# Attention scores as fp32 products in 32-row strips, eight in one run, in an attention and expert kernel

### What is the reference?

```python
q = x.reshape(B, T, H, d) * scale
k = cond_k.reshape(B, S, H, d) * scale
v = cond_v.reshape(B, S, H, d)
scores = jnp.einsum('bthd,bshd->bhts', q, k)
w = jax.nn.softmax(scores.astype(jnp.float32), axis=-1).astype(scores.dtype)
out = jnp.einsum('bhts,bshd->bthd', w, v).reshape(B, T, W)
return out @ w_proj.T + b_proj
```

### What was edited?

The keys are laid out with their zeros by the host, in fp32 and without parts, and come by one transfer into one of two tiles. The queries are transposed as two squares instead of eight. One block's scores are eight fp32 products over 32 rows each, in four row strips that write four PSUM banks; they stand in one run behind all transposes of the last block. The ring has seven uses a step instead of eight. On GpSimd the wait for `place_done` stands ahead of the row number and the two shifts. The diff, cut to its core:

```diff
-RING = (("p0", 0), ("p1", 0), ("q_a", -1), ("q_b", -1), ("n", 3), ("p2", 0), ("p3", 0), ("o", 1))
+RING = (("p0", 0), ("p1", 0), ("q", -1), ("n", 3), ("p2", 0), ("p3", 0), ("o", 1))
...
-            xn = sb("xn", [P, D], F32, a)
-            q_parts = [sb(f"q_parts{i}", [P, H, 2, 2, DH], F32, a) for i in range(2)]
-            q_t = sb("q_t", [P, PAIRS, P], F32R, a)
-            k_raw = [sb(f"k_raw{i}", [P, PAIRS, P], F32, a) for i in range(2)]
-            k_parts = [sb(f"k_parts{i}", [P, PAIRS, P], F32R, a) for i in range(2)]
-            k_t = sb("k_t", [P, PAIRS, 2, P], F32R, a)
+            xn = [sb(f"xn{i}", [P, KC, D // KC], F32, a) for i in range(2)]
+            q_t = sb("q_t", [P, KC, P], F32, a)
+            k_t = [sb(f"k_t{i}", [P, KC, 2, P], F32, a) for i in range(2)]
...
-                        sp.wait_ge(k_split, s.item(-1) + 1)
-                        for h in range(2):
-                            sp.dma_start(k_t[64 * h:64 * h + 64, :, h, :].bitcast(F32), k_parts[p][64 * h:64 * h + 64, :, :].bitcast(F32)).then_inc(k_ready, 16)
-
...
-                    if s.has(-4):
-                        p = s.side(-4)
-                        if s.has(-4, 2):
-                            sp.wait_ge(k_split, s.item(-4) - 1)
-                        for h in range(2):
-                            sp.dma_start(k_raw[p][64 * h:64 * h + 64, :, :],
-                                         spread(ctx_heads[bass.ds(s.item(-4), 1), h].rearrange("b d j s -> (b d) (j s)"), 0, 4)
-                                         ).then_inc(k_in[p], 16)
+                    if s.has(-2):
+                        p = s.side(-2)
+                        if s.has(-2, 2):
+                            sp.wait_ge(scores_done, s.item(-2) - 1)
+                        sp.dma_start(k_t[p][:, :, :, :].rearrange("p c h s -> p (c h s)"),
+                                     keys[bass.ds(s.item(-2), 1)].rearrange("b p k -> (b p) k")).then_inc(k_in[p], 16)
...
                             pool.wait_ge(row_out[r], 16 * s.turn(3, 4))
                         else:
                             pool.wait_ge(number_set, 6 + r)
+                    if s.has(5):
+                        pool.wait_ge(number_set, NUMBERS + s.item(5) + 1)
+                        pool.wait_ge(place_done, s.item(5) + 1)
+                    if s.has(3):
                         pool.tensor_tensor(row[r][:, D:D + 1], row[r][:, D:D + 1], const("round"), ALU.add).then_inc(number_set, 1)
 
                         pool.tensor_scalar(nm2[p][:, :], mv2[p][:, 0:1], rs2[p][:, 0:1], -1.0, ALU.mult, ALU.mult).then_inc(shift2, 1)
                     if s.has(-3):
                         pool.tensor_scalar(nm1[q][:, :], mv1[q][:, 0:1], rs1[q][:, 0:1], -1.0, ALU.mult, ALU.mult).then_inc(shift1, 1)
-                    if s.has(-2):
-                        p = s.side(-2)
-                        pool.wait_ge(k_neg, s.item(-2) + 1)
-                        pool.tensor_tensor(k_parts[p][:, :, :], k_raw[p][:, :, :], k_parts[p][:, :, :].bitcast(F32), ALU.add
-                                           ).then_inc(k_split, 1)
-                    if s.has(-2):
-                        p = s.side(-2)
-                        pool.wait_ge(norm1, s.item(-2) + 1)
-                        lo = [q_parts[p][:, :, c, 1, :] for c in range(2)]
-                        hi = [q_parts[p][:, :, c, 0, :] for c in range(2)]
-                        x_heads = xn[:, :].rearrange("p (h d) -> p h d", h=H)
-                        pool.tensor_tensor(lo[0], x_heads, hi[0], ALU.subtract).then_inc(q_lo, 1)
-                    if s.has(5):
-                        pool.wait_ge(number_set, NUMBERS + s.item(5) + 1)
-                        pool.wait_ge(place_done, s.item(5) + 1)
-                    if s.has(-2):
-                        pool.tensor_tensor(lo[1], x_heads, hi[1], ALU.subtract).then_inc(q_lo, 1)
                     if s.has(5):
                         r = s.side(5, 4)
                         pool.indirect_dma_start(
...
                     if s.has(-1):
-                        for n, name in enumerate(("q_a", "q_b")):
-                            read_ring(s, name, q_t[:, 4 * n:4 * n + 4, :], ACT.Copy)
-                    if s.has(-3):
-                        p, r = s.side(-3), s.side(-3, 4)
-                        act.wait_ge(shift1, s.item(-3) + 1)
-                        act.activation(q_parts[p][:, :, :, 0, :].bitcast(F32R),
-                                       spread(x_sb[r][:, :].rearrange("p (h d) -> p h d", h=H), 2, 2),
-                                       ACT.Identity, bias=nm1[p][:, 0:1], scale=rs1[p][:, 0:1])
+                        read_ring(s, "q", q_t[:, :, :], ACT.Copy)
...
                         p, r = s.side(-3), s.side(-3, 4)
-                        if s.has(-3, 1):
-                            act.wait_ge(q_lo, 2 * s.item(-3))
-                        act.activation(xn[:, :], x_sb[r][:, :], ACT.Identity, bias=nm1[p][:, 0:1], scale=rs1[p][:, 0:1]).then_inc(norm1, 1)
-                    if s.has(-3):
-                        p = s.side(-3)
-                        act.wait_ge(k_in[p], 32 * (s.turn(-3) + 1))
-                        if s.has(-3, 2):
-                            act.wait_ge(k_ready, 32 * (s.item(-3) - 1))
-                        act.activation(k_parts[p][:, :, :], k_raw[p][:, :, :], ACT.Copy, scale=const("minus_hi")).then_inc(k_neg, 1)
+                        act.wait_ge(shift1, s.item(-3) + 1)
+                        act.activation(xn[p][:, :, :].rearrange("p c (i e) -> p i c e", i=STRIPS),
+                                       x_sb[r][:, :].rearrange("p (i c e) -> p i c e", i=STRIPS, c=KC),
+                                       ACT.Identity, bias=nm1[p][:, 0:1], scale=rs1[p][:, 0:1]).then_inc(norm1, 1)
...
-                def scores(s, half):
-
-                    for j in range(PAIRS // 2):
-                        pair = PAIRS // 2 * half + j
-                        last = pe.matmul(psum_s[half][:, 2 * j:2 * j + 2, :], q_t[:, pair, :], k_t[:, pair, :, :],
-                                         start=True, stop=True)
-                    last.then_inc(scores_done[half], 1)
+                def scores(s):
+
+                    p = s.side(-1)
+                    for c in range(KC):
+                        for i in range(STRIPS):
+                            rows, at = slice(STRIP * i, STRIP * i + STRIP), 4 * (i % 2) + 2 * c
+                            last = pe.matmul(psum_s[i // 2][:, at:at + 2, :], q_t[rows, c, :], k_t[p][rows, c, :, :], start=True, stop=True)
+                    last.then_inc(scores_done, 1)
 
...
-                        pe.wait_ge(q_lo, 2 * (s.item(-1) + 1))
-                        parts = q_parts[s.side(-1)][:, :, :, :, :].rearrange("p (j h) c s d -> p j (h c s d)", h=2)
-                        transposes(s, "q_a", [parts[:, j, :] for j in range(4)])
-                        transposes(s, "q_b", [parts[:, j, :] for j in range(4, 8)])
+                        pe.wait_ge(norm1, s.item(-1) + 1)
+                        transposes(s, "q", [xn[s.side(-1)][:, c, :] for c in range(KC)])
...
-                    if s.has(-1):
-                        pe.wait_ge(ring_read, s.ring("q_b") + 1)
-                        pe.wait_ge(k_ready, 32 * (s.item(-1) + 1))
-                        scores(s, 0)
                     if s.has(0):
                         pe.wait_ge(shifted_done[1], s.item(0) + 1)
                         for n in range(2, 4):
                             transposes(s, f"p{n}", [shifted[1][:, 4 * n - 8 + j, :] for j in range(4)])
                     if s.has(-1):
-                        scores(s, 1)
+                        pe.wait_ge(ring_read, s.ring("q") + 1)
+                        pe.wait_ge(k_in[s.side(-1)], 16 * (s.turn(-1) + 1))
+                        scores(s)
...
                     b = s.item(0)
-                    dve.wait_ge(scores_done[half], b + 1)
+                    dve.wait_ge(scores_done, b + 1)
                     dve.tensor_reduce(smax[:, 8 * half:8 * half + 8], psum_s[half][:, :, :], AX.X, ALU.max).then_inc(row_max, 1)
...
 
-    heads = ctx.reshape(NB, P, PAIRS, 2, DH).transpose(0, 3, 4, 2, 1)
+    heads = ctx.reshape(NB, P, STRIPS, KC, 2, DH).transpose(0, 2, 4, 5, 3, 1)
+    keys = np.zeros((NB, STRIPS, 2, DH, KC, 2, P), ctx.dtype)
+    for h in range(2):
+        keys[:, :, h, :, :, h, :] = heads[:, :, h]
     w1 = np.asarray(L0_ffn_W1).transpose(0, 2, 1).reshape(E, 2, P, F)
...
-        "ctx_heads": heads,
+        "keys": keys.reshape(NB, P, KC * 2 * P),
```

More of the change, by code:

```diff
@@ L27 @@
 KC = D // P
+STRIPS = 4
+STRIP = P // STRIPS
 FC = F // P
@@ L49 @@
 for _name, _n in (("ident", P), ("before", P), ("region", E), ("taken_first", E), ("count_back", E), ("expert", E),
-                  ("full_rows", TOK // P), ("tile", TILES), ("tile_row", TILES), ("minus_hi", 1), ("lane", 1), ("power", 1), ("round", 1),
```

(13 more changed lines are left out.)

### What did one profiled run look like?

The page is one execution under the profiler, slowest core; times in us unless marked ns, Lnnn a source line. Parts: engine busy times, 40 slices in busy tenths (PEclk is TensorE's granted clock), DMA queues, the critical chain, the costliest instruction groups (busy, mean ns, idle before and its releaser), DMA issues.

```text
span 717.2 us, 15259 instructions
## 1 busy us (share of the span) xinstructions
PE 572.1 (80%) x4607; PEld 507.4 (71%) x4608; DVE 396.8 (55%) x1158; ACT 330.0 (46%) x768; POOL 276.7 (39%) x380
## 2 busy tenths in 40 slices
PE   0267876786877687787689539999999999999996
PEld 0256765674665565666577338999999999999995
DVE  4256765675776676676679454444444444444430
ACT  2256655574755574565666204242424333333331
POOL 3535463755554654464644311212121212121221
PEclk9998988998988997898989859999999999999999
DMA  4566667767756766776756041111010111101000
GB/s 123 116 187 184 190 168 174 187 189 177 179 160 178 194 158 158 177 180 180 177 161 194 32 160 32 45 32 45 28 43 30 34 40 31 44 25 42 30 11 1
DMA packets 68190, 80.61 MB, mean 112 GB/s; under 512 B 6077, under 2 KB 57792, under 8 KB 68032
## 3 DMA queue, kind: packets, MB, share of 16 engines
q1 hardware_dynamic: 63200, 70.58, 37.4%
q0 software_dynamic: 3408, 8.66, 3.4%
q10 hardware_dynamic: 1552, 1.00, 0.5%
HBM read 53.52 MB, written 10.82 MB: 90 GB/s over the span
## 4 chain that ended last, share of the span: by engine, by line
PE 55%; DMA 34%; SPq 5%; issue 2%; DVE 1%; POOL 1%; ACT 1%; ACTq 0%; POOLq 0%; DVEq 0%
DMA k_t<-k_parts 32%; PE scores L819 20%; PE sums L809 19%; PE scores L445 7%; PE transfer L438 7%; SPq L276 3%; SPq L269 2%; PE transfer L794 1%; DMA b_sb<-in_b_cols 1%; DMA routed<-row,spot_i 0%; PE sums L463 0%; PE sums L518 0%; PE sums L453 0%; POOL k_parts L343 0%; DMA t_in<-routed 0%
## 5 line engine op out<-in xcount | busy, mean ns | idle before, releaser
L779 ACT ACTIVATE hid<-scores,b_now 128x128 f32<-128x128 f32 x312 | 88.8, 368 | 178.7 <-PE scores L819 178.7
L819 PEld LDWEIGHTS scores<-t_nt,w_now 128*128 128x128 f32 x1248 | 146.7, 193 | 2.8 <-ACT t_nt L770 0.9
L819 PE MATMUL scores<-t_nt,w_now 128*128 128x128 f32 x1248 | 147.1, 277 | 0.5 <-ACT t_nt L770 0.5
L809 PE MATMUL sums<-w_sb,hid 128*128 x624 | 141.3, 380 | 0.9 <-ACT hid L779 0.9
L343 POOL TENSOR_TENSOR k_parts<-k_raw,k_parts 128x1024 fp32r<-128x1024 f32 x32 | 75.7, 2366 | 135.1 <-ACT k_parts L422 135.0
L809 PEld LDWEIGHTS sums<-w_sb,hid 128*128 128x128 f32 x624 | 115.6, 190 | 15.1 <-issue 1.1
L557 DVE TENSOR_REDUCE smax<-scores 128x8 f32<-128x1024 f32 x64 | 78.2, 1221 | 76.5 <-PE scores L445 75.8
L382 ACT ACTIVATE p_t<-transfer 128x512 f32<-128x512 f32 x128 | 70.9, 592 | 106.5 <-PE transfer L438 106.3
L445 PE MATMUL scores<-k_t,q_t 128*128 128x256 f32 x256 | 59.8, 370 | 70.6 <-DMA k_t<-k_parts 70.6
L752 POOL TENSOR_TENSOR rs<-ve,cst 128x1 f32<-128x1 f32 x39 | 22.0, 564 | 208.1 <-DVE ve L857 208.1
L838 DVE COPY w_now<-w_sb 128x2048 f32 x39 | 47.9, 1228 | 97.5 <-PE scores L819 94.2
(11 more groups left out here) (105 smaller groups left out, 767.8 us busy)
## 6 DMA issues: line engine op xcount, KB each, us to landing
k_raw<-in_ctx_heads SPq DMA_DIRECT2D x64, 256.0 KB
k_t<-k_parts SPq DMA_DIRECT2D x64, 256.0 KB
w_sb<-in_experts SPq DMA_DIRECT2D x32, 512.0 KB, 11.8
t_in<-routed SPq DMA_DIRECT2D x39, 136.0 KB, 2.2
v_one<-in_ctx_rows SPq DMA_DIRECT2D x32, 136.0 KB, 4.7
x_sb<-in_x SPq DMA_DIRECT2D x32, 128.0 KB, 6.3
xr_sb<-in_x SPq DMA_DIRECT2D x32, 128.0 KB
b_sb<-in_b SPq DMA_DIRECT2D x1, 1024.0 KB, 5.0
```

The lines of the kernel that those rows point to most:

```text
L779: act.activation(hid[p][:, c, :], psum_s[p][:, c, :], ACT.Relu, bias=b1_now[p][:, c:c + 1]).then_inc(hid_read, 1)
L809: last = pe.matmul(psum_m[p][:, 0:D], hid[p][:, c, :], w2, start=(c == 0), stop=(c == FC - 1))
L819: last = pe.matmul(psum_s[p][:, c, :], w_now[p][:, k, P * c:P * c + P], t_nt[p][:, k, :], start=(k == 0), stop=(k == KC - 1))
```

### What were the times without the change?

| What | Value |
|---|---|
| Time, median of three runs | 728.64 us |
| Span of the profiled execution (its own time is not listed apart from the span) | 717.2 us |
| Busy in the span: PE, PEld, DVE, ACT, POOL | 572.1, 507.4, 396.8, 330.0, 276.7 us |
| Share of the chain that ended last: PE, DMA | 55%, 34% |
| Share of the one transfer `k_t<-k_parts` in that chain | 32% |
| 100 to 340 us (20 blocks): PE scores waiting for `k_t<-k_parts` | 41.0 us, 20 times |
| 200 to 300 us: mean granted clock of TensorE, DMA share | 0.86, 0.68 |
| First products of the scores: start, and TensorE's idle time before | 31.29 us, 10.90 us |

### What was predicted before the run?

The prediction took the key copy's loop, 12.2 us a block, as the bound, replaced by a 12.0 us step with the routing wait. Savings of 5, 10 and 8 us, together 23 us, gave 706 us, range 682 to 745.

### What happened to the run time?

The kernel now needs 3.3% more time.

The changed kernel takes 748.81 us (median of 4 runs, 742.51 to 749.89) where the kernel before took 725.45 us (median of 4, 719.15 to 732.48): 1.0327 times as long, 95% interval 1.0236 to 1.0418. It is slower by 3.3%; 706 us was forecast. The profiled execution took 742.51 us with a span of 740.7 us.

The account below looks back on a forecast made before the run.

Parts of the forecast that it names:

- the length of the new step, 12.0 us: Attention loop: one block's step after the change, summed from routing wait to handing over; 0.2 us less than before.
- Reduce to place: From VectorE's reduce to the routing place: 5.3 us before, perhaps 5.0 us without GpSimd's long operations beside it.
- Place to start of x2n: GpSimd, behind the routing place: two or three small operations before x2n can start, 0.5 us.
- x2n to the end of the second weighing: From the start of x2n to the second weighing's end: 3.3 us, read from the kernel before.
- Ten transposes and a ring read: Behind the second weighing: ten transposes 1.1 us, from 0.87 us for eight, and a ring read 0.4 us.
- Products: TensorE's sixteen fp32 instructions for a block's scores: 1.3 us if row strips overlap, 4.1 us if not; 1.5 us taken.
- The price of the old step: Attention loop before the change, paced by the key copy: 24.5 us over two blocks, 12.2 us a block.
- The step without the moved wait: With copy and splits removed alone, VectorE's two reduces and subtractions, the transposes and the products remain: near 10 us.
- the forecast 5 us gained in the later blocks: Some 27 blocks with a routing wait, each step 0.2 us shorter: 5 us saved.
- The first products of the scores: Start of the attention stage: the first products were to come perhaps 8 us sooner.
- The first five blocks: Blocks with no routing wait: about 2 us saved in each, 10 us together.
- the strongest way to slower: Row strips run one after another, 2.6 us more in each of 32 blocks: 789 us; slower overall had chance 0.17.

### Why was the prediction wrong?

- **Direction.** A gain to 706 us was forecast, and the kernel became slower by 3.3%, 748.8 us. The main cause is that GpSimd waits for the routing place (the row to which a token is sent) ahead of the shift that x2n needs; x2n, the second normalization, is ScalarE's first operation of a step. With that wait put back in front of the scatter the same kernel takes 623.9 us: the place of three lines is worth 125 us, and the rest of the change saves about 15% against the kernel before, which took 732.3 us beside it.
- **The mechanism was named, and is confirmed.** The prediction said that the place comes some 5 us behind the block's first row maximum (the reduce) and holds up x2n and what follows it. x2n waits 4.06 us a step in the trace. With x2n moved behind ScalarE's reads of the transposes, and GpSimd left as it was, the time is 625.4 us. The Trainium skill, page "Perfetto Trace Analysis", section "Tensor Engine Instruction (MATMUL, LD_WEIGHTS)", says that ScalarE, VectorE and GpSimd take their instructions strictly in order. This trace agrees for ScalarE: exps whose input was there at 205.49 us began at 207.55 us, behind x2n.
- **The step that failed: the length of the new step, 12.0 us.** It was added up from rows at full clock; that the clock might fall while TensorE waits in mid-step stood beside the sum, unpriced. TensorE stands still for 2.05 us while ScalarE waits, and then runs at a granted clock of 0.50 for most of the rest of the step. Term by term, in a step of 13.68 us (201.79 to 215.47) of the change, and in one of 11.22 us (205.32 to 216.54) of the same kernel with three useless products in that gap, which kept the clock at 1.00:

| Part of the step | Forecast | Measured | With the clock at 1.00 |
|---|---|---|---|
| Reduce to place | 5.0 us | 4.61 us | 4.61 us |
| Place to start of x2n | 0.5 us | 0.64 us | 0.64 us |
| x2n to the end of the second weighing | 3.3 us | 4.29 us | 3.33 us |
| Ten transposes and a ring read | 1.5 us | 2.26 us | 1.43 us |
| Products | 1.5 us | 1.81 us | 1.15 us |
| Handing over to the next reduce | 0.2 us | 0.07 us | 0.06 us |

The three terms behind the start of x2n were put at 6.3 us; they took 8.36 us at the lower clock and 5.91 us at the full one. A price could be had beforehand: in the chain of the kernel before, eight transposes took 0.87 us at 213.11 and 1.71 us at 227.35.

- **What the clock was worth.** With the three useless products the time was 691.6 us, 57 us less than the change. Of the 125 us that the wait costs, 57 us go with the lower clock and 68 us are the wait itself. The change's own trace bears this out: two of its early steps kept the clock at 1.00 and took 11.22 and 11.23 us, wait included. With the clock held, the wait and all, the kernel was faster than before, as forecast.
- **The price of the old step was too high.** A step of the kernel before was put at 12.2 us, read from one pair of blocks; over 26 blocks it was 11.66 us. The new step was 13.23 us on the mean of the same blocks. So the forecast 5 us gained in the later blocks were in truth 40.7 us lost; of this error of some 46 us, about 32 us come from the new step and 14 us from the old one. The step without the moved wait, put near 10 us, measured 8.90 us.
- **The smaller terms.** The first products of the scores were expected 8 us sooner; they began at 13.96 instead of 31.29 us, and the first reduce came 16.4 us sooner. That the forecast of the start was too small hid part of the miss, by luck. The first five blocks were to save 10 us and saved 6.5 us; that what comes behind the first reduce of the last block would take 5.7 us longer was not foreseen. With the 40.7 us they make the 23.5 us by which the profiled span grew.
- **The products.** For the sixteen instructions of a block's scores, 1.3 us was the estimate if the row strips overlap and 4.1 us if they do not. At full clock they took 1.15 us, where four on the whole array take 1.03 us. The strips overlap 3.6-fold (4.12 / 1.15). The Trainium skill, page "TensorEngine Tiling (Array Packing)", section "Theoretical Speedup", gives up to four times for a dimension of 32 or less. The trace is near that. Strips that run one after another, which the prediction named as the strongest way to slower (789 us), did not happen.

### What carries over to other kernels?

A wait on an in-order engine can be paid by all that stands behind it, on that engine and on every engine that waits for one of those instructions (here 125 us for one wait on GpSimd); so put it directly in front of the one instruction that needs it. When a stretch of waiting is added to a step, price what TensorE does after it at the lower clock as well as at the full one, and look for a step in the same trace that lacks the wait. Read the length of a step over many steps, not from one pair.

### What was not expected of the hardware?

TensorE had been busy for 3.05 of the 3.75 us before its gap (202.30 to 206.05), and stood still for only 2.05 us; yet its granted clock was 0.50 from about 208.1 to 215 us, which is the 1.2 GHz level. With about 1.56 us of useless products in that gap it stayed at 1.00, the 2.4 GHz level, and the kernel was 57 us faster with more work. A gap of this length did not always bring the fall: TensorE's idle time before the query transposes is 2.13 us in this step, and 2.29 and 2.13 us in the two early steps that kept the clock at 1.00. What decides it stays open here.

In the kernel before, the same wait moved ahead, with nothing else changed, cost 9.4% (799.25 us), though the copy of the keys had set the pace: the scatter of the routed rows landed in a median of 8.7 us instead of 6.5 us, and its landing took the copy's place in the loop, with 26% of the chain of waits.
